# Pass 1 of a cross-attention: moving two of VectorE's ten merges per chunk ahead of the next PSUM reduction

## The diff under test

In cycles 3 and 11 of each chunk, the second merge (units copied third and fourth) and the seventh merge are issued right behind the low keys. Before, they came in cycles 4 and 12, behind that cycle's reduction. The other eight merges keep their places. GpSimd's first low piece waits for the second merge of the chunk in place of the first.

```diff
-        QUIET = (0, 3, 4)
+        QUIET = (1, 3, 4)
...
                             if y % 4 == 3 and exists(left, 1):
                                 low_keys(i + s, 1 - s, y // 4)
+                            if y % 8 == 3:
+
+                                merge(c, ready, cb == 0)
+                                ready += 1
                         merge_direct(c, s, cb == 0)
```

## The computation

```python
k = context @ Wk.T + bk            # context: 2 x 8192 x 384, 16 heads of 32
v = context @ Wv.T + bv
attn = jnp.einsum('bihd,bjhd->bhij', q, k) * SCALE
attn = jax.nn.softmax(attn, axis=-1)
```

## Baseline

| | |
|---|---|
| time, median of 3 | 2704.95 us |
| profiled execution | 2705.51 us, span 2703.7 us |
| TensorE (PE) busy | 2454.1 us, 91% |
| VectorE (DVE) busy | 2245.5 us, 83% |
| ScalarE (ACT) busy | 2029.6 us, 75% |
| GpSimd (POOL) busy | 253.4 us, 9% |
| reductions from PSUM, line 480 | 384, mean 1221 ns; 50.5 us idle before them |
| merges, line 489 | 300, mean 1217 ns; 2.0 us idle before them |

### One profiled run, no edit

The page is one execution under the profiler, slowest core; times in us unless marked ns, Lnnn a source line. Parts: engine busy times, 40 slices in busy tenths (PEclk is TensorE's granted clock), DMA queues, the critical chain, the costliest instruction groups (busy, mean ns, idle before and its releaser), DMA issues. The chain is left out here.

```text
span 2703.7 us, 37313 instructions
## 1 busy us (share of the span) xinstructions
PE 2454.1 (91%) x12550; PEld 1191.3 (44%) x12553; DVE 2245.5 (83%) x1747; ACT 2029.6 (75%) x2263; POOL 253.4 (9%) x234
## 2 busy tenths in 40 slices
PE   6999999979999994999999999999999995949695
PEld 3555555545555541333333333333333332733272
DVE  3799999989999996889998888999898995270486
ACT  3788888868788874888878898888888882448376
POOL 1122121231212103100000000000000001001000
PEclk9999999989999996999999999999999997979898
DMA  4343333323333334545564545454544441038000
GB/s 179 117 163 117 128 141 138 129 106 128 144 135 128 113 132 102 168 114 125 121 174 122 121 116 129 110 133 112 134 112 122 111 109 47 1 144 187 1 1 31
DMA packets 153380, 313.87 MB, mean 116 GB/s; under 512 B 15296, under 2 KB 15552, under 8 KB 151744
## 3 DMA queue, kind: packets, MB, share of 16 engines
q1 hardware_dynamic: 151728, 304.46, 38.9%
q0 software_dynamic: 1568, 8.39, 0.9%
HBM read 197.32 MB, written 115.47 MB: 116 GB/s over the span
## 5 line engine op out<-in xcount | busy, mean ns | idle before, releaser
L802 ACT ACTIVATE a_pr<-a_sps 128x1024 f32<-128x1024 f32 x1024 | 992.5, 1023 | 180.8 <-PE a_sps L695 149.7
L847 DVE TENSOR_TENSOR a_total<-a_pr,a_total 128x2048 f32<-128x2048 f32 x440 | 1014.0, 2305 | 93.5 <-ACT a_pr L802 50.1
L383 ACT ACTIVATE c_copied<-c_sps 128x1024 bf16<-128x1024 f32 x640 | 630.5, 1025 | 197.6 <-PE c_sps L442 139.2
L695 PE MATMUL a_sps<-a_qs,a_ks 98*128 98x512 f32 x2048 | 619.0, 424 | 30.7 <-DMA a_ks<-keys_low 18.2
L695 PEld LDWEIGHTS a_sps<-a_qs,a_ks 98*128 98x128 f32 x2048 | 347.0, 189 | 509.9 <-ACT a_pr L802 438.5
L708 PE MATMUL a_ops<-a_pr,a_v 128*32 128x512 f32 x4096 | 548.0, 607 | 0.1
L480 DVE TENSOR_REDUCE c_direct<-c_sps 128x2 f32<-128x1024 f32 x384 | 464.9, 1221 | 50.5 <-PE c_sps L442 49.2
L489 DVE TENSOR_TENSOR c_top<-c_copied,c_top 128x2048 bf16<-128x2048 bf16 x300 | 365.2, 1217 | 2.0 <-ACT c_copied L383 0.7
L442 PE MATMUL c_sps<-c_kh,context_qh 32*128 32x512 f32 x2048 | 318.7, 504 | 36.8 <-DVE c_direct L480 22.0
L416 PE MATMUL c_pps<-context_parts,context_wk 128*128 128x512 f32 x1152 | 335.4, 418 | 18.0 <-DVE c_kl L474 11.5
L422 PE MATMUL c_pps<-context_wv,context_parts 128*128 128x512 f32 x1152 | 336.1, 419 | 0.0
(11 more groups left out here) (199 smaller groups left out, 1431.8 us busy)
## 6 DMA issues: line engine op xcount, KB each, us to landing
a_ks<-keys_high SPq DMA_DIRECT2D x256, 256.0 KB, 3.8
keys_high<-c_kh SPq DMA_DIRECT2D x32, 1024.0 KB, 4.4
keys_low<-c_kl SPq DMA_DIRECT2D x32, 1024.0 KB, 6.7
values<-c_vs SPq DMA_DIRECT2D x32, 1024.0 KB, 8.1
a_ks<-keys_low SPq DMA_DIRECT2D x128, 256.0 KB, 4.5
a_v<-values SPq DMA_DIRECT2D x128, 256.0 KB, 2.7
context_cx<-in_context SPq DMA_DIRECT2D x32, 768.0 KB, 4.2
a_qs<-queries_high SPq DMA_DIRECT2D x16, 256.0 KB
```

Source lines behind the costliest of these rows:

```text
L383: act.activation(copied[:, a // 2 % 2, a % 2, :], s_ps[SLOTS[s * NS + n]][:, :, :].rearrange("p e k -> p (e k)"), ACT.Copy).then_inc(s_cop ...
L695: last = pe.matmul(s_ps[SLOTS[u]][:, e, :], ks[:, s, j, t * P:(t + 1) * P], qs[:, r, j, :], start=True, stop=True)
L802: act.activation(pr[:, u % NP, :, :], s_ps[SLOTS[u]][:, :, :], ACT.Exp).then_inc(exp_done, 1)
L847: dve.tensor_tensor(to, unit, to, ALU.add).then_inc(summed, 2)
```

## A guess before measuring

Neither TensorE nor VectorE alone was taken to pace pass 1, but TensorE's busy time set the ceiling: 0.88 us a chunk, 27 us. About 0.6 us realised times 31 chunks is 19 us, giving 2686 us, range 2676 to 2698 us.

## Measured

New time over old: 0.9882, so faster.

The changed kernel takes 2673.65 us (median of 4 runs, 2668.20 to 2676.11), the kernel before 2704.88 us beside it: a ratio of 0.9882 (95% interval 0.9867 to 0.9896), 31.2 us less. The profiled execution after is the fastest of the four, with a span of 2666.4 us against 2703.7 us. VectorE copies out the maxima that end pass 1 at 1011.2 us in place of 1044.2 us, 33 us earlier (so pass 1 of the kernel before ended near 1044 us, and not near 1010 us as said ahead of the prediction); the rest of the difference of the two spans lies in code that is the same in both.

A forecast was written before the change was run, and what follows sets the result against it.

The forecast's parts named there:

- This part of the forecast: Pass 1, fourth and twelfth cycles: VectorE idles behind the low keys for TensorE's next unit; a ready merge can run there.
- printed wait of 0.47 us: VectorE's wait behind the low keys in the fourth cycle, same pattern in the twelfth; claimed to disappear, pair ending 0.5 us earlier.
- The step that failed: Pass 1 chunk: gain capped by TensorE's busy time at 0.88 us a chunk, about 0.6 us of it counted.
- TensorE's own work: Ceiling on the gain in pass 1: 29.8 minus 28.92 busy is 0.88 us a chunk, times 31 chunks 27 us.
- 0.6 us as realised: Share of the 0.88 us a chunk expected as gain, since TensorE and VectorE then stand close to full.
- its 19 us: Total gain forecast for pass 1: 31 chunks times 0.6 us.
- ScalarE's earlier copy: ScalarE stood 0.92 us until the fourth cycle's merge freed its buffer; claimed it can copy earlier.
- TensorE's stalls of 0.16 and 0.28 us: TensorE held 0.16 us by ScalarE's late copy and 0.28 us by later low keys; both claimed to vanish.
- Still runs beside PSUM reductions: GpSimd's low piece, moved behind the chunk's second merge, was claimed to run beside PSUM reductions still; no size given.
- The way to slower: TensorE waits for the PSUM buffer the postponed reduction frees: 0.66 us at 62 places, 2746 us; chance of slower 0.05.
- The way to no change: TensorE's pace already sets the chunk, so the wait moves to the next reduction: 2705 us; chance of same 0.10.

## Afterwards

### Why the prediction was right in direction and wrong in size

**What bounds, and the main cause.** VectorE paces pass 1 where it is not kept waiting, and twice a chunk it stood idle behind the low keys, waiting for TensorE to finish the next score unit, while two copied units lay ready to be merged. Moving the merge into that idle time is the gain: chunks went from 29.76 and 29.17 us in turn to 28.65 and 28.07 us, idle time before the reductions from 50.5 to 22.7 us, and the kernel from 2704.88 to 2673.65 us. With one place changed alone the kernel took 2690.65 us, about half the gain, and the wait stayed (0.45 us) at the place left as it was. With a third of TensorE's products left out the old order had no such wait either, and at full clock a chunk took 27.66 us in both orders: what VectorE had waited for was TensorE's work. This part of the forecast held.

**The size of the idle time.** The forecast named the printed wait of 0.47 us at each of the two places, but its sum did not go by it. The distance of the starts says more than the printed wait: low keys at 625.92 and reduction at 627.14 are 1.22 us apart, and low keys with no wait behind them take 0.66 us (0.67 us after the change), so 0.56 us were lost. A printed wait starts at the end of the instruction before, and that end overlaps the next start by some 0.09 us when nothing waits. Twice 0.56 us is 1.12 us a chunk; 1.1 us was measured.

**The step that failed.** The forecast took its gain from a ceiling, "TensorE's own work": 28.92 busy microseconds in a chunk of 29.8 leave 0.88 us, and of these it counted 0.6 us as realised, a share that no row gives. Measured were 1.1 us a chunk, more than that ceiling allows. TensorE's busy time was no floor. After the change the same matmuls at the same full clock are 28.18 us of busy time in a longer chunk where they were 29.02 us, and 27.29 us in a shorter one where they were 28.11 us. The score matmuls' busy time fell from 318.7 to 292.3 us with the mean of one at 504 and 503 ns, so the 26 us were not work: a record of four score matmuls lasts 0.50 us where the next matmul starts 0.43 us after them, and four that took 0.13 us longer show no idle time, only a longer record. With four copy buffers and the old order the same group was busy 292.3 us as well, and the kernel took 2705.88 us: busy time fell and no time was won. The Trainium skill's "Trainium Kernel Development and Optimization", section Performance Expectations, states that matmul busy time is a bad measure of how close a kernel is to roofline, because matmuls are pipelined. This case's trace agrees, by the 29.02 and the 28.18 us for the same work.

By the distances of its starts (nine products and eight score matmuls, which make two of a chunk's 16 cycles, in 1.36, 0.43, 1.13 and 0.43 us) TensorE's own work is an estimated 26.8 us a chunk, less than VectorE's, so the sum should have run on VectorE. VectorE's 12 reductions, 10 merges, 4 low keys and one small merge take 27.66 us a chunk when nothing is waited for, as the kernels with a third of the products left out showed at full clock. Two places at 0.56 us in 29 chunks are 32 us, by which the time would have been forecast near 2672 us. That the forecast was not further off is luck: its 19 us are a guessed share of a ceiling that busy time had set too low.

**ScalarE's earlier copy.** The forecast let the gain come partly from ScalarE no longer standing 0.92 us for the merge, and from TensorE's stalls of 0.16 and 0.28 us going with it. ScalarE's wait did vanish, and so did most of TensorE's wait for copies in pass 1 (10.1 to 2.8 us), but neither was worth time: with four copy buffers, which take ScalarE's wait away without moving a merge, the kernel took 2705.88 us. The stall of 0.28 us for the low keys did not vanish at all (0.29 us after): TensorE came earlier to the same point as VectorE did.

**GpSimd's piece.** "Still runs beside PSUM reductions" was right, and weighed too lightly. With the merges early and GpSimd's piece in its old place, the kernel took 2694.86 us: the merge of the fourth cycle had a pitch of 1.90 us in place of 1.13 us, because the piece had started 0.39 us ahead of it. With the piece late and the merges in their old places it took 2712.96 us, as the piece then ran into the third merge (1.40 us). Only together do they cost nothing: the early merge puts two reductions next to each other, and the piece of 1.28 us fits beside their 2.26 us. Of the 31 us, 21 hang on this one number in `QUIET`, though it wins nothing by itself. The Trainium skill's "SBUF — State Buffer", section Who interferes with whom, states that a VectorE instruction with two SBUF inputs contends with a GpSimd instruction that reads SBUF, that the later one waits until the first is done, and that `tensor_reduce` on trn2 never contends. These runs agree: 1.98 us for a merge that overlapped the piece, 1.21 to 1.22 us for the reductions that did.

**The way to slower.** TensorE might have stood waiting for the PSUM buffer that the postponed reduction frees. It did so rarely: its waits for reductions in pass 1 add up to 24.8 us after and 22.0 us before, and 13.0 us of either is one single wait.

**The way to no change.** If TensorE's pace had set the chunk, the wait would only have moved to the next reduction. That is what the last chunk of the pass shows, which has no low keys: its wait moved there (0.54 us before, 0.65 us after) and its 26.5 us stayed. TensorE has no products to do there and itself waited for copies and reductions to free its buffers, 9.0 us in all after the change, so in that chunk it is not TensorE's work that holds VectorE up. Over pass 1 VectorE's waits for TensorE's units fell from 49.2 to 21.8 us, so in the other chunks more than half of them went.

**Left open.** The four times after spread over 7.9 us, those before over 1.8 us beside them; no run isolates why. What the kernels with a third of the products left out would take at a steady full clock was not measured over a whole run; the 2651 and 2654 us for the two orders are estimates. Why longer and shorter chunks alternate in both kernels is not shown.

### What to carry to other kernels

On an engine that works in order, look for idle time just ahead of an instruction whose input comes late, and put there an instruction whose inputs already lie ready; its worth is the distance of starts less the undisturbed pitch, times the places. Take the floor from the engine whose records are not stretched by waiting: TensorE's busy time fell by 0.8 us a chunk with no matmul removed. And when a two-input VectorE instruction moves, move GpSimd's work that reads SBUF out of its new place as well: here that was 21 of 31 us.

### What the runs showed of the hardware that was not expected

- Less TensorE work made the changed kernel slower: with a third of its products left out it took 2717.43 us against 2673.65 us. The mean granted clock of the profiled executions was 0.904 against 0.958. In one stretch TensorE was busy 8.4 of 10 us, some 4 us later waited 1.2 us for low keys, its longest wait from 800 to 900 us, and right after it the granted clock fell from 1.00 to 0.50, the 1.2 GHz level, for some 80 us.
- A merge that meets a running GpSimd piece of 1.28 us is held for all that is left of it: in two runs, with the piece 0.39 us ahead and 0.87 us ahead of it, it ended 1.08 us after the piece, near its own undisturbed pitch of 1.13 us. Reductions from PSUM beside such pieces kept 1.22 us.
- Two moved merges gain 0.56 us each per chunk, and add up: 0.55 us a chunk for one place, 1.1 us for both.
